# A Macaron block (expert layer, linear attention, expert layer): one fp32 second product, gates through DRAM, and the attention chain placed earlier

**Profiler page.** The page is one execution under the profiler, slowest core; times in us unless marked ns, Lnnn a source line. Parts: engine busy times, 40 slices in busy tenths (PEclk is TensorE's granted clock), DMA queues, the critical chain, the costliest instruction groups (busy, mean ns, idle before and its releaser), DMA issues.

```text
span 697.5 us, 7463 instructions
## 1 busy us (share of the span) xinstructions
PE 590.9 (85%) x2436; PEld 404.3 (58%) x2436; DVE 491.4 (70%) x862; ACT 405.6 (58%) x660; POOL 204.1 (29%) x217
## 2 busy tenths in 40 slices
PE   3899999878999777795577899977877956899997
PEld 3788877765555433454365655544444525688885
DVE  4888777776645998865558465489898355876665
ACT  3599998667566222345247656633224704799995
POOL 0022112012531676640001144056655100122212
PEclk9999999989999998899778899999799978999999
DMA  5223000000000000000000000000000000000000
GB/s 183 62 89 121 1 0 1 1 0 1 1 0 1 0 1 0 2 0 0 1 0 1 0 1 0 1 16 0 1 0 2 0 1 0 15 1 1 15 1 16
DMA packets 2487, 9.41 MB, mean 13 GB/s; under 512 B 272, under 2 KB 272, under 8 KB 2192
## 3 DMA queue, kind: packets, MB, share of 16 engines
q1 hardware_dynamic: 2448, 8.93, 3.8%
HBM read 7.88 MB, written 1.05 MB: 13 GB/s over the span
## 4 chain that ended last, share of the span: by engine, by line
PE 54%; DVE 22%; issue 15%; ACT 5%; POOL 3%; DMA 1%; POOLq 0%; ACTq 0%; DVEq 0%; SPq 0%
PE U L189 7%; PE U L191 6%; PE U L190 6%; PE Y L207 6%; PE Y L206 6%; PE Y L208 6%; DVE pool_a L686 4%; PE U L217 3%; DVE hlo L665 3%; ACT hhi L477 2%; DVE xnt L609 2%; DVE R L678 2%; PE R L276 2%; POOL xT L833 1%; PE OB L253 1%
## 5 line engine op out<-in xcount | busy, mean ns | idle before, releaser
L665 DVE TENSOR_TENSOR hlo<-h,hhi 128x512 fp32r<-128x512 f32 x256 | 202.2, 801 | 157.3 <-ACT hhi L477 156.8
L476 ACT ACTIVATE h<-U,small 128x512 f32<-128x512 f32 x256 | 178.2, 696 | 204.5 <-PE U L191 190.5
L833 POOL TENSOR_TENSOR xT<-xT,gy 128x512 f32<-128x512 f32 x64 | 87.0, 1359 | 414.6 <-DVE gy L672 414.6
L477 ACT ACTIVATE hhi<-U,small 128x512 fp32r<-128x512 f32 x256 | 176.9, 691 | 0.0
L189 PE MATMUL U<-xhi,wlo 128*128 128x512 f32 x256 | 123.4, 482 | 3.1 <-DVE wlo L591 1.7
L191 PE MATMUL U<-xhi,whi 128*128 128x512 f32 x256 | 105.4, 412 | 0.0
L190 PE MATMUL U<-xlo,whi 128*128 128x512 f32 x256 | 105.2, 411 | 0.0
L206 PE MATMUL Y<-hhi,wlo 128*128 128x512 f32 x256 | 104.4, 408 | 0.0
L207 PE MATMUL Y<-hlo,whi 128*128 128x512 f32 x256 | 103.8, 405 | 0.0
L208 PE MATMUL Y<-hhi,whi 128*128 128x512 f32 x256 | 102.9, 402 | 0.0
L844 POOL TENSOR_TENSOR qs<-q,pool_a 128x512 f32<-128x512 f32 x64 | 80.7, 1261 | 26.6 <-DVE pool_a L686 26.6
(11 more groups left out here) (130 smaller groups left out, 642.8 us busy)
## 6 DMA issues: line engine op xcount, KB each, us to landing
pool_a<-wexp_dram SPq DMA_DIRECT2D x8, 512.0 KB, 3.7
small<-small_dram SPq DMA_DIRECT2D x1, 1134.0 KB, 9.6
xT<-xT_dram SPq DMA_DIRECT2D x2, 512.0 KB, 5.6
pool_a<-const_dram SPq DMA_DIRECT2D x1, 1024.0 KB, 5.8
out_dram<-xT SPq DMA_DIRECT2D x4, 256.0 KB, 2.0
const<-const_dram SPq DMA_DIRECT2D x1, 416.0 KB, 5.6
```

The costliest lines, as they stand in the source:

```text
L476: act.activation(h32[:, n % H32, :], src, ACT.Relu, bias=bias)
L477: act.activation(hhi[:, n % HS, :], src, ACT.Relu, bias=bias).then_inc(h_f, 1)
L665: dve.tensor_tensor(hlo[:, n % HS, :], h32[:, n % H32, :], hhi[:, n % HS, :], ALU.subtract).then_inc(h_lo, 1)
L833: pool.tensor_tensor(dst, dst, gy[:, g % 2, :], ALU.add).then_inc(acc, 1)
```

**Old kernel.**

| what | value |
|---|---|
| median of 3 runs | 703.28 us (701.75 to 703.43) |
| profiled execution's own time | 699.3 us |
| its span | 697.5 us, mean granted clock 0.936 |
| TensorE busy | 590.9 us (85%) |
| VectorE busy | 491.4 us (70%) |
| ScalarE busy | 405.6 us (58%) |
| GpSimd busy | 204.1 us (29%) |
| granted clock, 320 to 360 us and 560 to 600 us | 0.79 and 0.76 |
| the 64 scans run | about 224 to 301 us and 457 to 538 us |
| quarter tiles started, 620 to 680 us (experts alone) | 42 |

**Computes.**

```python
def ffn(x):                                   # E=8 experts, F=512, top 2
    probs = softmax(x @ router_w.T)
    top_w, top_idx = top_k(probs, 2); top_w /= top_w.sum(-1) + 1e-9
    h = relu(einsum('tc,efc->tef', x, w1) + b1)
    y = einsum('tef,ecf->tec', h, w2) + b2    # all experts, then the chosen two
    return (y[chosen] * top_w).sum()
def attn(x):                                  # 4 heads, K=16, V=32
    delta = shifted(x) - x
    z = tanh((x + delta * mu_x) @ W_x1.T)     # five groups of 32
    mus = einsum('blnr,dnr->blnd', z, W_x2) + x_bias
    r, w, k, v, g = projections of (x + delta * mu_i)
    # per head: o_t = r_t (S + u * k_t v_t);  S = exp(-exp(w_t)) * S + k_t v_t
    return (group_norm(o) * gn_weight + gn_bias) * silu(g) @ W_o.T
x = x + 0.5 * ffn(layernorm(x))
x = x + attn(layernorm(x))
x = x + 0.5 * ffn(layernorm(x))
```

**Modification.** The second product, the gates, and the places of the attention.

The second expert product takes fp32 weights and fp32 hidden values in one fp32 matmul, so neither a low part of the hidden values nor split second weights are made. The gates of a stage are normalised for both sequences at once, transposed once to 64 rows, written to DRAM and read back by four DMAs that copy the rows over all partitions. The second product follows the first by two quarter tiles instead of four. Loads are smaller and in another order, and the routing of stage 0 stands beside its first quarter tiles. The attention's steps stand closer together, the three spare PSUM banks change roles from stage to stage, and group norm, output projection and the next layer norm stand beside the last 24 quarter tiles. Two scans a quarter tile were there before, too. The residual's output offset is now a product of its own.

```diff
-T_AN, T_Z, T_MUS, T_PR, T_SC, T_PO = 6, 13, 17, 27, 35, 55
-H32, HS, QS, SS = 4, 6, 8, 4
+LAG = 2
+EQ = 2
+NQ = E // EQ
+HS, QS, SS = 5, 8, 4
+T_Z, T_MUS, T_PR, T_SC = 8, 9, 14, 20
+T_PO = T_SC + NV // 2 + 4
+T_XA, T_XT, T_XC = T_PO + 9, T_PO + 11, T_PO + 15
+T_LN1 = 40
...
+def combine_slot(g):
+
+    i = g % TILES
+    return 4 * g + 6 + (3 if i == 0 else 0)
...
+            def gates_write(s):
+                sp.wait_ge(g_row, s + 1)
+                sp.dma_start(gate_dram[s], gate_rows[:, :]).then_inc(g_out[s], 16)
+                sp.wait_ge(g_out[s], 16)
+
+            def gates_read(s, b):
+                if s > 0:
+                    sp.wait_ge(comb, (s - 1) * TILES + (b + 1) * E)
+                rows = gate_dram[s].rearrange("(b k e t) p -> b k (e t p)", b=NB, k=NQ, e=EQ)
+                for k in range(NQ):
+                    sp.dma_start(G[:, b, k * EQ:(k + 1) * EQ, :].rearrange("p e n -> p (e n)"),
+                                 rows[b, k].partition_broadcast(P)).then_inc(g_in[b][k], 16)
...
-                pe.wait_ge(h_lo, n + 1)
-                dst = Y[g % 2][:, :]
-                mm(dst, wlo[:, e, 1, f, :], hhi[:, n % HS, :], start=(f == 0), stop=False)
-                mm(dst, whi[:, e, 1, f, :], hlo[:, n % HS, :], start=False, stop=False)
-                mm(dst, whi[:, e, 1, f, :], hhi[:, n % HS, :], start=False, stop=(f == FC - 1)).then_inc(down, 1)
+                pe.wait_ge(h_f, n + 1)
+                mm(Y[g % 2][:, :], w2[:, g % E, f, :], hid[:, n % HS, :], start=(f == 0), stop=(f == FC - 1)).then_inc(down, 1)
...
-                    last = pe.transpose(U[item % 3][:, t * P:(t + 1) * P], gate[:, 4 * b + t, e:e + 1].to_broadcast([P, P]), ident)
...
+            def gates_turn(s):
+                pe.wait_ge(gates, s + 1)
+                pe.transpose(A(s, 2)[0:64, P:2 * P], gate[:, :, :, :].rearrange("p b e t -> p (b e t)"), ident).then_inc(g_T, 1)
...
+                if t == T_XA:
+                    out_scaled(s, h)
+                if t == T_XT:
                     for b in range(NB):
                         prep_src(s + 1, b)
+                if t == T_XC:
+                    for b in range(NB):
+                        to_channels(LN_FFN[s + 1] + b, A(s + 1, 1 - b))
...
-                act.activation(h32[:, n % H32, :], src, ACT.Relu, bias=bias)
-                act.activation(hhi[:, n % HS, :], src, ACT.Relu, bias=bias).then_inc(h_f, 1)
+                act.activation(hid[:, n % HS, :], U[n % 3][:, :], ACT.Relu, bias=w(W_B1 + n % (E * FC), 1)).then_inc(h_f, 1)
...
-            def split_h(n):
-                dve.wait_ge(h_f, n + 1)
-                dve.tensor_tensor(hlo[:, n % HS, :], h32[:, n % H32, :], hhi[:, n % HS, :], ALU.subtract).then_inc(h_lo, 1)
```

More of the change, by code:

```diff
@@ L96, in program @@
         rs = sb("rs", [P, 8, 8])
[L97 to L101, removed]
+        gate = sb("gate", [P, NB, E, 4])
+        gate_rows = sb("gate_rows", [NB * E * 4, P])
+        G = sb("G", [P, NB, E, NT])
+        hid = sb("hid", [P, HS, NT])
         gy = sb("gy", [P, 2, NT])
         xa = sb("xa", [P, NB, NT + 1])
-        qs = sb("qs", [P, QS, NT])
-        delta, xm, z0, z1 = qs[:, 0:2, :], qs[:, 2:4, :], qs[:, 4:6, :], qs[0:64, 6, :]
+        aw = sb("aw", [P, NT])
+        quk = sb("quk", [P, NT])
         q = sb("q", [P, NT])
@@ L150, in _ @@
             xi = xT_in.rearrange("p (h b n) -> p h b n", h=2, b=NB)
[L151 to L159, removed]
+            wi = wexp_in.rearrange("p (e a n) -> p e a n", e=E, a=2)
@@ new lines, in _ @@
+            sp.dma_start(xT[:, 0, 0, :], xi[:, 0, 0]).then_inc(x_in[0], 16)
+            sp.dma_start(ident, const_in[:, C_ID:C_ID + P]).then_inc(id_l, 16)
+            sp.dma_start(w(W_RT, W_ALL - W_RT), small_in[:, W_RT:W_ALL]).then_inc(vec_l, 16)
+            sp.dma_start(xT[:, 0, 1, :], xi[:, 0, 1]).then_inc(x_in[1], 16)
+            weights(0)
+            sp.dma_start(const[:, C_ID + P:C_SEL], const_in[:, C_ID + P:C_SEL]).then_inc(const_l, 16)
+            for e in range(1, 4):
+                weights(e)
@@ L160, in _ @@
+            gates_write(0)
+            gates_read(0, 0)
+            for e in range(4, E):
+                weights(e)
+            gates_read(0, 1)
+            sp.dma_start(xT[:, 1, :, :], xi[:, 1]).then_inc(xh1_in, 16)
+            sp.dma_start(w(0, W_RT), small_in[:, 0:W_RT]).then_inc(small_l, 16)
             sp.dma_start(sel_raw, const_in[:, C_SEL:C_ALL]).then_inc(sel_l, 16)
-            sp.wait_ge(x_in, 16)
-            sp.dma_start(xT[:, 1, :, :], xi[:, 1]).then_inc(x_in, 16)
-            ov = out.rearrange("p (h b n) -> p h b n", h=2, b=NB)
@@ L164, in _ @@
-            for s in (2, 3):
+            for s in range(1, 4):
+                gates_write(s)
                 for b in range(NB):
-                    sp.wait_ge(acc, s * STEPS + (b + 1) * E)
-                    sp.dma_start(ov[:, s - 2, b], xT[:, s - 2, b, :]).then_inc(out_done, 16)
+                    gates_read(s, b)
+                if s >= 2:
+                    for b in range(NB):
+                        if s == 2 and b == 1:
+                            continue
+                        if s == 3 and b == 0:
+                            sp.wait_ge(acc, 3 * TILES)
+                            sp.dma_start(ov[:, 0, 1], xT[:, 0, 1, :]).then_inc(out_done, 16)
+                        sp.wait_ge(acc, s * TILES + (b + 1) * E)
+                        sp.dma_start(ov[:, s - 2, b], xT[:, s - 2, b, :]).then_inc(out_done, 16)
@@ L173, in _, with ffn_up @@
             mm = pe.matmul
[L175 to L182, removed]
+            def ffn_up(n):
+                s, b, e, f = n // SLOTS, n // (E * FC) % NB, n // FC % E, n % FC
+                if n >= 3:
+                    pe.wait_ge(h_f, n - 2)
+                if f == 0 and e == 0:
                     pe.wait_ge(xn_hi, 2 * s + b + 1)
@@ L200, in ffn_down @@
-            def ffn_down(g, f):
-                e, n = g % E, g * FC + f
+                    pe.wait_ge(w1hi_s, e + 1)
+                    pe.wait_ge(w1lo_s, e + 1)
+                dst = U[n % 3][:, :]
+                mm(dst, w1lo[:, e, f, :], xhi[:, b, :], start=True, stop=False)
+                mm(dst, w1hi[:, e, f, :], xlo[:, b, :], start=False, stop=False)
+                mm(dst, w1hi[:, e, f, :], xhi[:, b, :], start=False, stop=True).then_inc(up, 1)
+            def ffn_down(n):
+                g, f = n // FC, n % FC
+                if g < E and f == 0:
+                    pe.wait_ge(w2_in[g], 16)
@@ L254, in logits, with z_of, mus_of @@
                 last.then_inc(lg, 1)
[L256 to L269, removed]
+            def gates_turn(s):
+                pe.wait_ge(gates, s + 1)
+                pe.transpose(A(s, 2)[0:64, P:2 * P], gate[:, :, :, :].rearrange("p b e t -> p (b e t)"), ident).then_inc(g_T, 1)
+            def z_of(s, h):
+                pe.wait_ge(small_l, 16)
+                pe.wait_ge(xm_r, h + 1)
+                pe.wait_ge(g_row, s + 1)
+                for b in range(NB):
+                    mm(A(s, (2, 0)[b])[:, :], w(W_X1, P), xm[:, b, :], start=True, stop=True).then_inc(z_p, 1)
+                for b in range(NB):
+                    last = mm(A(s, 1)[32 * b:32 * b + 32, :], w(W_X1 + P, 32), xm[:, b, :], start=True, stop=True)
+                last.then_inc(z_p, 1)
+            def mus_of(s, h, n):
                 i, b = MIX[n // NB], n % NB
@@ L323, in centre, with variance, out_offset, out_scaled @@
                         c0 = C_CEN if g == g2 else C_CEN + P
-                        last = mm(A[g][:, :], const[:, c0:c0 + P], o[:, g2, :], start=(g2 == 0), stop=(g2 == 1))
+                        last = mm(A(s, 1 + g)[:, :], const[:, c0:c0 + P], o[:, g2, :], start=(g2 == 0), stop=(g2 == 1))
                     last.then_inc(cen, 1)
-            def variance(h):
+            def variance(s, h):
                 pe.wait_ge(sq_r, NG * (h + 1))
                 for g in range(NG):
-                    last = mm(A[2][:, :], const[:, C_AVG:C_AVG + P], xm[:, g, :], start=(g == 0), stop=(g == 1))
+                    last = mm(A(s, 0)[:, :], const[:, C_AVG:C_AVG + P], sq[:, g, :], start=(g == 0), stop=(g == 1))
                 last.then_inc(var_p, 1)
-            def out_proj(h):
+            def out_offset(s, h):
+                pe.wait_ge(yoff_r, NG * (h + 1))
+                pe.wait_ge(sd_r, h + 1)
+                pe.wait_ge(ysc_r, NG * (h + 1))
+                for b in range(NB):
+                    for g in range(NG):
+                        mm(A(s, b)[:, :], w(W_O + (g * NB + b) * P, P), y_off[:, g, :], start=(g == 0), stop=False)
+            def out_scaled(s, h):
                 pe.wait_ge(yo_r, NG * (h + 1))
@@ L336, in out_proj @@
                     for g in range(NG):
-                        last = mm(A[2 * (1 - b)][:, :], w(W_O + (g * NB + b) * P, P), o[:, g, :], start=(g == 0), stop=(g == 1))
```

(208 more changed lines are left out.)

477 lines of the change are left out of this document (212 added, 265 removed).

**After the run.** The kernel now needs 10.7% less time.

The changed kernel takes 627.61 us (median of 4 runs, 623.95 to 629.2) against 702.51 us for the kernel before on the same chip: a ratio of 0.8932, with a 95% interval of 0.8885 to 0.8979. That is 75 us less. The forecast was 660 us, with a range down to 642 us: the sign was right, the size too small. Ratios are taken from the fast runs alone; of the four runs with the fp32 product alone one was slow, and it counts in their median but not in their ratio.

The account below looks back on a forecast made before the run. The prediction took TensorE to set the pace in expert-only stages and VectorE while scans run. Its terms summed as 703 - 26 - 50 - 20 - 7 + 36 + 13 + 11 = 660 us, between 642 and 685.

Parts of the forecast that it names:

- VectorE's relief: Beside the scans, dropping the 0.80 us subtraction cuts VectorE from 4.85 to 4.05 us per quarter tile, saving 26 us.
- ScalarE's dropped pass: ScalarE loses one 0.69 us activation pass, near the limit, but this hardly ends a wait; no saving was counted.
- The fp32 product: On TensorE, the second expert product costs 0.14 us more per quarter tile, 36 us over 256 if nothing hides it.
- changeover: On TensorE, switching between the two kinds of product costs about 0.1 us, included in the 0.14 us per quarter tile.
- The boundary: Behind each attention stage, running the chain beside the last 24 quarter tiles saves 25 us each, 50 us in all.
- The denser start of the attention stages: At the start of both attention stages, denser steps save 10 us each, 20 us in all.
- The start-up: At the kernel's start, smaller loads and later routing save about 7 us.
- scan stages where TensorE now limits: In the scan stages, TensorE becoming the limit costs some 13 us.
- gates that come by way of DRAM: Waits for gates routed through DRAM cost 11 us.

**Why the prediction named the right side but too small a gain.**

**The main cause.** The largest part of the 75 us that was measured alone is that VectorE no longer subtracts. With one 128 x 512 subtraction per quarter tile put back on VectorE alone, the changed kernel took 666.9 in place of 627.6 us: 39.3 us. With ScalarE's second pass as well it took 680.95 us, 53.3 us in all. TensorE executed the same instructions in all three; its idle time went from 51.2 to 73.4 and 81.1 us, and its mean granted clock from 0.986 to 0.959 and 0.951. So a load on engines that are busy for under half of the time without it, for results that nobody reads, cost a twelfth of the kernel. The figure is near and not exact: the subtraction put back took 0.86 us on average, the old one 0.80 us, but TensorE had to wait for the old one's result and not for this one's.

**The relief was mis-sized.** The prediction allowed VectorE's relief 26 us, beside the scans alone, and said of ScalarE's dropped pass that it would hardly end a wait. The traces of the four kernels, by stretch (us; the two attention stages are taken together, with the number of their quarter tiles in each stretch, before and after the change):

| stretch | before | changed | subtraction back | both loads back |
|---|---|---|---|---|
| start and first expert-only stage | 124.5 | 129.2 | 130.1 | 132.8 |
| ahead of the scans (70, then 40) | 196.2 | 127.8 | 137.4 | 141.3 |
| beside the scans (32) | 158.9 | 137.4 | 157.2 | 159.1 |
| behind the scans (26, then 56) | 105.1 | 120.4 | 124.8 | 128.6 |
| last expert-only stage | 112.8 | 111.3 | 115.1 | 116.9 |

Beside the scans the reckoning was near: 26 us forecast, 21.5 us less after the change, 19.8 us back with the subtraction. But 18.7 of the 38.5 us between the two spans came from elsewhere: 9.6 us from ahead of the scans, 4.4 us from behind them and 4.7 us from the expert-only stages with the start. Ahead of the scans layer norm, routing and mixing form a chain that goes through VectorE and ScalarE in program order, and with the subtraction back TensorE's wait for VectorE's normalised tokens in this stretch of the first attention stage grew from 2.5 to 5.7 us. That each link of such a chain waits for the job in hand on an engine that isn't full is the likely reason; no run showed it link by link. ScalarE's second pass added 14.0 us, where the prediction had nothing. It was put back ahead of the pass that TensorE's next product waits for, so how much of the 14.0 us is its length and how much its place is open.

**The fp32 product was overcharged.** The prediction charged 0.14 us per quarter tile net, 36 us in all; its own parts, 0.16 us for the product and 0.1 us for a changeover less 0.09 us of transposes, make even 0.17 us. The 0.86 us for an fp32 product against 0.70 us for three fp32r ones held. The 0.1 us of changeover didn't: a quarter tile went from 1.51 us, transposes included, to 1.56 us. Three fp32r products in place of the fp32 one, with no low part made for them, made the changed kernel 31.7 us faster, and the 256 transposes put back made it 19.2 us slower; net the exchange costs 12.5 us. This is 23 us of the miss. The Trainium skill, "FP8 and Floating Point Precision", section "TensorE Precision Notes", says that a true fp32 product is four passes of high and low parts through the array. The traces come out a little lower: 0.86 us against 0.233 us for one fp32r product of the same size is a factor of 3.7.

**The boundary was cheaper, but mostly not by the place.** The prediction gave 50 us to the chain's place beside the last 24 quarter tiles. Moved back to quarter tiles 54 to 63, the chain cost 630.0 in place of 627.6 us in all, and behind the scans 5.6 us at both boundaries together. Yet the boundaries did get cheaper. Before, the 105.1 us behind the scans held 26 quarter tiles, at 1.51 us each 39.3, so 65.8 us went to the chain. After, 120.4 us hold 56, at 1.56 us each 87.4, which leaves 33.0 us. So 32.8 us were saved at the two boundaries, not 50; 8.3 us of them come back with both loads, 5.6 us with the old place. If these simply add, the other 19 us are left for the divided output projection, a layer norm that begins before the last quarter tiles, and scans that end long before the chain; none was tried alone.

**The denser start of the attention stages.** 20 us were forecast. By the same count the stretches ahead of the scans went from 90.5 to 65.4 us beyond their quarter tiles, 25.1 us less, but 13.5 us of that come back with both loads, so 11.6 us are left for the denser steps.

**The start-up gave nothing.** 7 us were forecast. The first expert product starts 9.2 us earlier, but the 64 quarter tiles of the first stage took 13.9 us longer, with the routing now among them; only 3.2 us of that (64 x 0.05) are the dearer quarter tile. The first attention stage began 4.7 us later than before.

**The clock had no term of its own.** By the mean granted clock, TensorE's time at the lower level of 1.2 GHz is an estimated 2 x (1 - 0.936) x 697.5 = 89 us before and 2 x (1 - 0.986) x 626.1 = 18 us after. In the kernel before, the clock is lower where TensorE waited: in the first attention stage 0.96 ahead of the scans, 0.90 beside them and 0.86 behind them, with TensorE idle for 8, 23 and 30% of these stretches. Two traces with equal TensorE work price it: with both loads back, 29.9 us more idle time went with a clock of 0.951 in place of 0.986, and TensorE was busy for 22.8 us longer. So idle time removed was worth more than its own length here. The Trainium skill, "TensorE: Matmul & The Clock Gate", section "Part 1: The HAM clock gate", says that 1.2 GHz is the default and that activity lifts it; the traces agree, in that the stretches with more idle time show the lower clock.

**Charges that never came.** The prediction charged 13 us for scan stages where TensorE now limits, though it also said that TensorE's work there fits below VectorE's. They don't show: the stretches beside the scans took 137.4 us with VectorE busy for most of them (60.0 of 68.5 us in the first), and 2.1 us less when TensorE's products were made cheaper. Nor do the 11 us for gates that come by way of DRAM: TensorE waited 2.0 us in all for a sum that needs the gates, though a read of them takes 7.7 us from issue to landing.

**What stays open.** The fp32 product alone, in the kernel before, which brings the relief of VectorE and ScalarE with it, took 675.7 in place of 702.2 us, 27.5 us less by the ratio. That agrees roughly with 53.3 us of relief less 31.7 us for the product, 21.6 us. Of the other 48 us the transposes are 19.2 and the late place 2.4 us by the total times. Some 26 us are not parted: the boundary's new form, the denser steps ahead of the scans, the gate copy, and what the parts do to each other. The loads were put back into the changed kernel only, so the shares hold there; in the old order they can differ.

**What to carry to other kernels.**

Before you credit a new placement, ask how much of the stall came from the queue of the engines that the chain runs through: a side load of 0.86 us per quarter tile, on an engine that was busy for 44% of the time without it, cost 39 us here, and moving the chain cost 2 to 6. An exchange that makes the limiting engine's own work dearer (31.7 us) can pay if it takes more off the engines beside it (53.3 us); price both with a load put back into the finished kernel. Add to each idle microsecond of TensorE what the lower clock takes beside it. And follow an earlier start to the end of the stage before you count it: 9.2 us at the first product were gone by the end of the first stage.

**What the runs showed of the hardware.**

A switch between fp32 and fp32r products in every quarter tile costs nothing in the rate: 0.86 + 3 x 0.233 = 1.56 us. Four 128 x 128 fp32 transposes between such products add 0.43 us. Eight 512 KB reads of gates, each copied over all partitions, were issued in the last stage, from 530.9 us on. From 530 to 540 us the DMA engines were 84% busy, and TensorE was idle for 2.0 us, waiting for the first sum that needs the gates; from 540 to 550 us they were 48% busy, and TensorE was busy throughout at full clock. With the subtraction back on VectorE, GpSimd's 128 x 1 copies of the carry between scans took 327 in place of 183 ns and its 128 x 512 products 1261 in place of 1187 ns; why is not shown.
